# The high parts of layer 3's weights: converting transfers issued by GpSimd in place of ScalarE copies, with a new stage order

## The edit

The 16 chunks of layer 3 no longer get their high part from ScalarE. GpSimd issues a transfer for each chunk (`w_cast`) that reads the f32 weights once more from HBM and writes them as f16 to the place of the high part; it waits for what the copy waited for, the low part two chunks earlier, and the first two also for the load of layer 3's first part. The f32 chunk is still loaded as before, and the subtraction, still on GpSimd, waits for that load and for the converting transfer. Two semaphores, used in turn, count these transfers. The lists of stages of all four compute engines and the uses of the PSUM banks are put in a new order; the work of the other stages is the same. The diff, cut: the orders of TensorE, VectorE and the banks, and parts of those of ScalarE and GpSimd, are left out.

```diff
@@ -257,6 +257,7 @@
         ATT = "max shift exp sum rinv p"
         att = {n: tile_sems(n, ATT) for n in ("second", "media")}
         s_out = sem("stored")
+        s_cast = [sem(f"cast_{i}") for i in range(SHIFT)]
 
         s_high, s_split = ({n: sem(f"weights_{what}_{n}") for n in split_of} for what in ("high", "split"))
 
@@ -275,10 +276,8 @@
 
             if n == 1:
                 eng.wait_ge(s_w1[3 + min(i // GU_CHUNKS, NI // 2)], 16)
-            elif n == 2:
+            else:
                 eng.wait_ge(s_w2[1 + i * CHUNK // (WM_O - WM_Q)], 16)
-            else:
-                eng.wait_ge(s_w3[sum(i >= first for first in W3_CHUNKS[1:])], 16)
             if i >= SHIFT:
                 eng.wait_ge(s_split[n], i - SHIFT + 1)
             elif n == 2:
...
@@ -1113,99 +1112,83 @@
             l1_rows(1, 1)
             l1_cpv(0, 0)
             l1_cpv(0, 1)
-            w_high(2, 2)
             l1_x2T(1)
             l1_squares(0, 2)
             l1_cq(1)
             l1_rows(0, 2)
             l1_x3T(0)
-            w_high(3, 0)
+            w_high(2, 2)
             l1_cs(1, 0)
-            w_high(3, 1)
+            l1_cs(1, 1)
+            l1_cpT(1, 0)
...
-            l1_cs(1, 1)
-            w_high(2, 5)
-            l1_tanh(0, 0)
-            l1_cpT(1, 0)
-            l1_tanh(0, 1)
             l1_cpT(1, 1)
             l1_cpv(1, 0)
+            l1_tanh(0, 1)
             l1_cpv(1, 1)
             l1_squares(1, 2)
-            w_high(3, 2)
             l1_rows(1, 2)
             l1_tanh(0, 2)
+            w_high(2, 5)
             l1_x3T(1)
             w_high(2, 6)
             w_high(2, 7)
+            l1_tanh(1, 0)
+            l1_tanh(1, 1)
+            l1_tanh(1, 2)
             w_high(2, 8)
             w_high(2, 9)
-            l1_tanh(1, 0)
-            w_high(3, 3)
-            w_high(2, 10)
-            l1_tanh(1, 1)
-            w_high(3, 4)
-            l1_tanh(1, 2)
             m_q(2, 0, 0)
             m_q(2, 0, 1)
-            w_high(3, 5)
-            w_high(3, 6)
...
@@ -1630,9 +1613,22 @@
                 pool.wait_ge(filled[n], v)
                 spread_cross(nc.gpsimd, g, c).then_inc(s1[g][f"k{c}"], 1)
 
+            def w_cast(i):
+
+                if i < SHIFT:
+                    pool.wait_ge(s_w3[0], 16)
+                else:
+                    pool.wait_ge(s_split[3], i - SHIFT + 1)
+                at = WM_Q + i * CHUNK
+                pool.dma_start(split_parts(3, i)[0], A["w3"][:, at:at + CHUNK]).then_inc(s_cast[i % SHIFT], 16)
+
             def w_low(n, i):
                 hi, lo = split_parts(n, i)
-                pool.wait_ge(s_high[n], i + 1)
+                if n == 3:
+                    pool.wait_ge(s_w3[sum(i >= first for first in W3_CHUNKS[1:])], 16)
+                    pool.wait_ge(s_cast[i % SHIFT], 16 * (i // SHIFT + 1))
+                else:
+                    pool.wait_ge(s_high[n], i + 1)
                 nc.gpsimd.tensor_tensor(lo, loaded_chunk(n, i), hi, ALU.subtract).then_inc(s_split[n], 1)
 
 
@@ -1645,73 +1641,89 @@
             l1_rsqrt(0, 0)
             l0_rsqrt(1)
             w_low(1, 0)
-            l1_rsqrt(1, 0)
             w_low(1, 1)
             w_low(1, 2)
+            l1_rsqrt(1, 0)
             w_low(1, 3)
+            w_low(1, 4)
             l1_spread(0)
-            w_low(1, 4)
             w_low(1, 5)
+            l1_cspread(0, 0)
             w_low(1, 6)
             w_low(1, 7)
+            w_low(1, 8)
             l1_spread(1)
-            l1_cspread(0, 0)
             l1_rsqrt(0, 1)
-            w_low(2, 0)
             l1_cspread(0, 1)
...
             l1_cspread(1, 0)
-            w_low(1, 11)
             l1_rsqrt(0, 2)
-            w_low(1, 12)
             w_low(1, 13)
             w_low(1, 14)
+            w_low(2, 2)
+            w_low(1, 15)
+            w_cast(0)
+            w_low(1, 16)
+            w_cast(1)
+            w_low(2, 3)
             w_low(3, 0)
-            w_low(2, 2)
-            w_low(2, 3)
-            w_low(1, 15)
             w_low(3, 1)
+            l1_rsqrt(1, 2)
             w_low(2, 4)
-            w_low(1, 16)
-            l1_rsqrt(1, 2)
+            w_low(1, 17)
+            w_cast(2)
             w_low(2, 5)
-            w_low(1, 17)
             w_low(2, 6)
             w_low(3, 2)
+            m_rsqrt(2, 0, 0)
+            w_cast(3)
             w_low(2, 7)
+            w_cast(4)
+            w_low(3, 3)
+            w_cast(5)
+            w_low(3, 4)
+            w_cast(6)
+            w_low(3, 5)
             w_low(2, 8)
+            m_rsqrt(2, 1, 0)
+            w_cast(7)
+            w_low(3, 6)
+            w_cast(8)
             w_low(2, 9)
-            m_rsqrt(2, 0, 0)
-            w_low(2, 10)
-            w_low(3, 3)
-            w_low(3, 4)
-            m_rsqrt(2, 1, 0)
-            w_low(2, 11)
-            w_low(3, 5)
-            w_low(2, 12)
-            w_low(3, 6)
             w_low(3, 7)
             w_low(3, 8)
+            w_cast(10)
+            w_cast(9)
+            w_low(2, 10)
             w_low(3, 9)
+            w_low(3, 10)
+            w_cast(11)
+            w_low(2, 11)
+            w_cast(12)
+            w_low(2, 12)
             w_low(2, 13)
             m_rsqrt(2, 0, 1)
+            w_low(3, 11)
             w_low(2, 14)
+            m_rsqrt(2, 1, 1)
             w_low(2, 15)
-            w_low(3, 10)
-            m_rsqrt(2, 1, 1)
-            w_low(3, 11)
             m_rsqrt(3, 0, 0)
+            w_cast(13)
             w_low(3, 12)
             w_low(3, 13)
             m_rsqrt(3, 1, 0)
+            w_cast(14)
+            w_cast(15)
             w_low(3, 14)
+            w_low(3, 15)
             m_rsqrt(3, 0, 1)
```

More of the change, by code:

```diff
@@ L704, in _ @@
             l0_scores(0)
+            l0_gate_x(0)
             l0_scores(1)
-            l0_gate_x(0)
+            setup_rope(0)
             l0_probs(0)
-            l1_ckv(1)
             l0_read(0)
-            setup_rope(0)
+            m_k(2, 0, 0)
+            l0_gate(0)
             l0_probs(1)
-            l0_gate(0)
             l0_read(1)
-            m_k(2, 1, 0)
-            setup_shares(0)
             l0_gate_x(1)
             l0_gate(1)
+            m_v(2, 1, 0)
+            setup_shares(0)
+            l1_ckv(0)
+            m_k(2, 1, 0)
+            m_v(2, 0, 0)
+            l1_xT(0)
             m_v(2, 1, 1)
[L719 to L722, removed]
             l1_qk(0, 0)
             l1_qk(0, 1)
+            l1_qT(0, 0)
             l1_v(0)
-            l1_qT(0, 0)
+            l1_qT(0, 1)
+            l1_ckv(1)
             l1_xT(1)
-            l1_qT(0, 1)
-            m_v(2, 1, 0)
+            l1_s(0, 0)
             l1_qk(1, 0)
-            l1_s(0, 0)
             l1_s(0, 1)
+            l1_v(1)
             l1_qk(1, 1)
-            m_v(2, 0, 0)
-            l1_v(1)
             m_k(2, 0, 1)
+            l1_pT(0, 0)
+            m_k(2, 1, 1)
+            l1_pT(0, 1)
             l1_qT(1, 0)
-            l1_pT(0, 0)
-            l1_pT(0, 1)
-            l1_qT(1, 1)
             l1_pv(0, 0)
@@ L744, in _ @@
             l1_dense(0, 1)
+            l1_qT(1, 1)
             l1_s(1, 0)
@@ L751, in _ @@
             l1_cs(0, 0)
+            l1_pT(1, 1)
             l1_cs(0, 1)
-            l1_pT(1, 1)
             l1_pv(1, 0)
@@ L782, in _ @@
             l1_gu(1, 2)
+            m_xT(2, 0)
             l1_down(1, 0)
-            m_xT(2, 0)
             l1_down(1, 1)
@@ L788, in _ @@
             m_q(2, 0, 1)
+            m_s(2, 0, 0)
             m_xT(2, 1)
-            m_s(2, 0, 0)
             m_s(2, 0, 1)
+            m_v(3, 0, 1)
             m_q(2, 1, 0)
-            m_k(3, 0, 0)
             m_q(2, 1, 1)
+            m_s(2, 1, 0)
             m_pT(2, 0, 0)
-            m_s(2, 1, 0)
-            m_pT(2, 0, 1)
             m_s(2, 1, 1)
             m_pv(2, 0, 0)
+            m_pT(2, 0, 1)
+            m_v(3, 1, 0)
+            m_v(3, 1, 1)
             m_pv(2, 0, 1)
-            m_v(3, 0, 0)
+            m_wo(2, 0, 0)
             m_pT(2, 1, 0)
-            m_wo(2, 0, 0)
+            m_wo(2, 0, 1)
             m_pT(2, 1, 1)
-            m_wo(2, 0, 1)
             m_pv(2, 1, 0)
             m_pv(2, 1, 1)
-            m_k(3, 1, 1)
+            m_k(3, 0, 0)
             m_wo(2, 1, 0)
@@ L811, in _ @@
             m_wo(2, 1, 1)
[L812 to L815, removed]
+            m_k(3, 1, 1)
             m_w1(2, 0, 0)
             m_k(3, 0, 1)
+            m_x2T(2, 1)
+            m_w1(2, 0, 1)
             m_w1(2, 1, 0)
@@ L821, in _ @@
             m_w1(2, 1, 1)
+            m_k(3, 1, 0)
             m_w2(2, 1, 0)
             m_xT(3, 0)
-            m_k(3, 1, 0)
             m_w2(2, 1, 1)
+            m_v(3, 0, 0)
             m_q(3, 0, 0)
@@ L834, in _ @@
             m_pT(3, 0, 0)
-            m_v(3, 1, 0)
             m_pv(3, 0, 0)
@@ L839, in _ @@
             m_pv(3, 0, 1)
+            m_wo(3, 0, 0)
             m_pT(3, 1, 0)
-            m_wo(3, 0, 0)
             m_wo(3, 0, 1)
```

(200 more changed lines are left out.)

## The program it belongs to

```python
def L0(hidden_states, memory, W_mem, W_gate, b_gate, norm_w):      # D = 256
    memory_proj = einsum('bme,de->bmd', memory, W_mem)
    attn = softmax(einsum('bnd,bmd->bnm', hidden_states, memory_proj) / sqrt(D))
    memory_context = einsum('bnm,bmd->bnd', attn, memory_proj)
    gate = sigmoid(einsum('bnf,df->bnd', concat([hidden_states, memory_context]), W_gate) + b_gate)
    return rmsnorm(hidden_states + gate * memory_context, norm_w)

def L1(x, encoder_outputs, token_type_ids, position_ids, ...):     # two experts, v and l, by token
    h = rms_norm(x, ln_in_w)
    q, k, v = expert_qkv(h)                                        # rotary on q and k, 16 heads of 16
    x = x + expert_dense(causal_attention(q, k, v))
    x = x + cross_attention(rms_norm(x), encoder_outputs) @ cdense_w   # 16 heads of 8
    h = rms_norm(x)
    return x + expert_down(silu(expert_gate(h)) * expert_up(h))    # inner width 688

def L2_and_L3(x, media, media_mask, ...):                          # each with weights of its own
    q = layernorm(x) @ Wq                                          # 256 -> 1024, 16 heads of 64
    k, v = split(media @ Wkv)                                      # 128 -> 2 x 1024
    x = x + tanh(attn_gate) * (softmax(mask(q @ k.T / 8)) @ v) @ Wo
    return x + tanh(ff_gate) * gelu(layernorm(x) @ W1) @ W2        # 256 -> 1024 -> 256
```

## Baseline

| | before |
|---|---|
| time, median of 3 runs (lowest to highest) | 185.0 us (184.86 to 185.09) |
| time of the profiled execution | 186.35 us |
| its span, slowest core (all cores 182.0 to 184.5) | 184.5 us |
| TensorE matmul busy | 161.2 us (87%) |
| VectorE busy | 121.0 us (66%) |
| ScalarE busy | 120.4 us (65%) |
| GpSimd busy | 93.7 us (51%) |
| granted TensorE clock, medians of the two dies | 0.999 and 1.000 |
| chain that ended last, by engine | PE 60%, DVE 14%, ACT 10%, issue 6%, POOL 5%, DMA 2% |

### Profiler output for the unedited kernel

One profiled execution on the slowest core, in us unless ns is written; L12 is line 12 of the kernel. 1 busy time (PEld: TensorE's weight loads), 2 busy tenths in 40 slices (PEclk: granted clock), 3 DMA queues, 4 the chain that ended last, 5 costly groups with the idle time before them and its releaser, 6 DMA issues.

```text
span 184.5 us, 4598 instructions; the slowest of 8 cores (182.0 to 184.5 us)
## 1 busy us (share of the span) xinstructions
PE 161.2 (87%) x1780; PEld 125.1 (68%) x1780; DVE 121.0 (66%) x269; ACT 120.4 (65%) x358; POOL 93.7 (51%) x92
## 2 busy tenths in 40 slices
PE   0899989899858766969999999999999999978893
PEld 0687876367224333948796787789799986967792
DVE  0062368998889818776779695757647687567631
ACT  2245778578779877746460369969886598973440
POOL 8910368496995898977793143546305300042000
PEclk9999999999999999999999999999999999999999
DMA  5999999999900180000048400000000000000001
GB/s 90 293 333 322 334 338 357 318 343 334 299 24 0 43 306 0 4 0 0 4 124 281 169 4 0 4 0 5 0 4 0 4 0 4 0 4 0 4 0 57
DMA packets 4196, 20.30 MB, mean 110 GB/s; under 512 B 592, under 2 KB 1488, under 8 KB 2512
## 3 DMA queue, kind: packets, MB, share of 16 engines
q1 hardware_dynamic: 4176, 20.02, 33.4%
HBM read 19.75 MB, written 0.26 MB: 109 GB/s over the span
## 4 chain that ended last, share of the span: by engine, by line
PE 60%; DVE 14%; ACT 10%; issue 6%; POOL 5%; DMA 2%; SPq 0%; POOLq 0%; ACTq 0%
PE bank_C L373 16%; PE bank_A L373 11%; PE bank_D L373 10%; PE bank_B L373 10%; ACT e L946 5%; POOL wA L1636 3%; PE bank_A L650 2%; DMA cst<-in_constants 2%; DVE e L1351 2%; DVE mx L1333 2%; DVE k L323 2%; POOL wB L1636 1%; PE bank_A L502 1%; DVE mx L1336 1%; PE bank_C L502 1%
## 5 line engine op out<-in xcount | busy, mean ns | idle before, releaser
L1636 POOL TENSOR_TENSOR wA<-wA 128x512 f16<-128x512 f32 x34 | 40.9, 1214 | 37.8 <-ACT wA L862 31.5
L1636 POOL TENSOR_TENSOR wB<-wB 128x512 f16<-128x512 f32 x16 | 19.6, 1231 | 9.9 <-ACT wB L862 9.8
L1600 POOL TENSOR_TENSOR stats<-stats,neghalf 128x1 f32<-128x1 f32 x16 | 9.1, 569 | 12.8 <-DVE stats L1226 12.0
L1351 DVE TENSOR_TENSOR e<-e,mx 128x512 f32<-128x512 f32 x16 | 12.5, 784 | 0.5
L862 ACT ACTIVATE wB<-wB 128x512 f16<-128x512 f32 x16 | 10.1, 636 | 3.6 <-POOL wB L1636 3.6
L373 PE MATMUL bank_A<-wB,at 128*128 128x256 f16 x96 | 11.6, 272 | 0.0
L1410 DVE CAST wA<-wA 128x512 f16<-128x512 f32 x18 | 10.1, 585 | 1.5 <-POOL wA L1636 1.5
L946 ACT ACTIVATE e<-bank_A,mx 128x64 f32<-128x64 f32 x32 | 9.5, 329 | 1.5 <-DVE mx L1336 1.5
L862 ACT ACTIVATE wA<-wA 128x512 f16<-128x512 f32 x16 | 10.1, 637 | 0.5 <-POOL wA L1636 0.4
L373 PEld LDWEIGHTS bank_A<-wB,at 128*128 128x128 f16 x96 | 9.2, 98 | 1.3 <-issue 0.4
L1605 POOL TENSOR_SCALAR stats<-stats 128x1 f32<-128x1 f32 x8 | 2.5, 307 | 14.5 <-ACT pT L878 14.4
(11 more groups left out here) (335 smaller groups left out, 460.1 us busy)
## 6 DMA issues: line engine op xcount, KB each, us to landing
wB<-in_w SPq DMA_DIRECT2D x5, 1024.0 KB, 31.8
wA<-in_w SPq DMA_DIRECT2D x5, 1024.0 KB, 16.9
wA<-in_w SPq DMA_DIRECT2D x2, 1536.0 KB, 11.4
wA<-in_w SPq DMA_DIRECT2D x1, 1792.0 KB, 27.3
wA<-in_w SPq DMA_DIRECT2D x2, 512.0 KB, 9.0
w<-in_w_gate SPq DMA_DIRECT2D x1, 512.0 KB, 6.4
wB<-in_w SPq DMA_DIRECT2D x1, 512.0 KB, 7.6
w<-in_w SPq DMA_DIRECT2D x1, 512.0 KB, 9.7
```

What stands on the lines that cost most here:

```text
L1351: nc.vector.tensor_tensor(heads(e[c][g][:]), heads(e[c][g][:]), mx[c][g][:, 0, :].unsqueeze(2).broadcast_to([P, NH // NC, S]), ALU.mult).t ...
L1600: nc.gpsimd.tensor_tensor(stats[g][:, 9:10], stats[g][:, 8:9], neghalf[:], ALU.pow).then_inc(sems["r"], 1)
L1636: nc.gpsimd.tensor_tensor(lo, loaded_chunk(n, i), hi, ALU.subtract).then_inc(s_split[n], 1)
```

## Expected

TensorE was taken as the limit nearly everywhere from 5 to 165 us. Terms -2.6 + 1.1 = -1.5 us gave 183.5 us, range 180.0 to 188.0; faster 0.58, same 0.12, slower 0.30.

## On the chip

The edit cost 8.9% of the run time.

The changed kernel is slower: the ratio to the kernel before is 1.0886 (95% interval 1.0850 to 1.0921), against a forecast of about 0.992. Two of its four runs were disturbed on one die (208.7 and 209.1 us) and are left out of the ratio; the others took 201.44 and 201.68 us, beside 185.05 us before.

A forecast was written before the change was run, and what follows sets the result against it.

The forecast's parts named there:

- Where TensorE's gaps are: TensorE limits nearly everywhere from 5 to 165 us; gaps a new order could close lie in layer 1 and late layer 3.
- The gain from removing the copies: Removing 16 ScalarE copies: 1 to 2 us in layer 1, about 0.6 us on layer 3's last copies, nothing between.
- a chain of three subtractions from 71.39 to 74.8 us: Layer 1: ScalarE's exponentials start at 75.41 us only after three GpSimd subtractions, with ScalarE held at a layer-3 copy.
- the gain in layer 1: From 65 to 82 us, ScalarE no longer standing at a layer-3 copy that waits for GpSimd's subtractions: 1 to 2 us.
- GpSimd's free time: GpSimd has 9 us free from 82 to 104 us, so the added load is mostly absorbed there.
- the issue: Each of 16 issues takes GpSimd 0.4 to 1.2 us, 6 to 19 us in all.
- the landing: A quarter of a megabyte lands in about 3.8 us; a subtraction often stands one or two instructions behind its transfer.
- a loss of 1.1 us: Cost of the added GpSimd load, mostly absorbed; 3 to 8 us of issues stand ahead of layer 2's second root.
- its strongest way to the other side: Issues above 1.2 us and landing waits hold GpSimd's queue; layers 2 and 3 roots 1 to 2 us late: about 188 us.

## Looking back

### Why the prediction was wrong, step by step

**The measured outcome and its main cause.** The kernel went from 185.05 to about 201.6 us. The main cause is GpSimd's issuing of the 16 transfers: with the stage orders of the kernel before, 16 such transfers that nobody waits for made it 10.9 us slower, and the real ones, in place of the copies, 13 us. In the traces many of VectorE's operations that work within SBUF stand still while GpSimd goes through subtractions, or issues with subtractions right behind them, without a pause (the two multiplies that read PSUM behind each transpose kept their 0.40 us), and TensorE stands behind them.

**Where TensorE's gaps are.** The prediction put TensorE as the limit from 5 to 165 us. That holds for the kernel before, and it is why the loss was large: an engine that works 21.7 of 22 us (from 82 to 104 us) has no slack for a VectorE operation that stands 2 to 4 us in front of it. In the changed kernel it worked 10.13 of the 16 us from 104 to 120 us.

**The gain from removing the copies (forecast 1.6 to 2.6 us, of which 1 to 2 us in layer 1) had the wrong sign.** This is the first step that failed. It rested on ScalarE standing at copies of layer 3, and on a chain of three subtractions from 71.39 to 74.8 us. Both were misreadings. In the kernel before, ScalarE stood 0.5 us in all ahead of its 16 copies of layer 3. Of the three subtractions only one belongs to layer 3, and the copy that waited for the last of them writes wB, so it is one of layer 2, which the change keeps:

```profile
74.87 0.63 ACT L862 ACTIVATE wB<-wB 128x512 f16<-128x512 f32 x1 [1.20 <-POOL wB L1636]
```

With layer 3's high parts made by nobody and the old orders kept, the stretch that holds this place, from the last but one root of layer 1 to the second root of layer 2, took 36.0 us, as before (from 68.12 to 104.14 us there): the gain in layer 1 was nothing. And behind it the kernel lost: it took 190.0 us instead of 185.2. The prediction took a ScalarE copy as a cost only, but the copies paced GpSimd. A subtraction behind a reciprocal root had to wait for its copy, and in that pause VectorE's multiply behind the root ran in 0.41 us. Without the pause the subtraction started first, and the multiply took 1.24 us, four more times than before, each time ahead of TensorE's transposes.

**GpSimd's free time was the wrong currency.** This is the step that failed most. The forecast was right on the issue (0.4 to 1.2 us each; measured 0.57 us in the median, 9.4 us in all) and near on the landing (3.8 us; measured 3.5 us in the median, 9.5 us at the longest, while three large loads ran). It then held the sum against the 9 us that GpSimd sat idle from 82 to 104 us, and booked a loss of 1.1 us, for which it gave no working; the 16 transfers cost 8.3 us on top of a kernel without high parts. VectorE used those idle microseconds. In the changed kernel the multiply behind a root stood through the issue and the subtraction that follow the root:

```profile
153.77 0.55 POOL L1583 TENSOR_TENSOR stats<-stats,neghalf 128x1 f32<-128x1 f32 x1 [6.62 <-DVE stats L1209]
...
154.27 0.60 POOL L1623 DMA_DIRECT2D wA<-in_w  x1
154.35 1.87 DVE L1397 TENSOR_SCALAR pT<-x,stats 128x256 f32<-128x256 f32 x1 [0.66 <-POOL stats L1583]
...
154.89 1.17 POOL L1632 TENSOR_TENSOR wA<-wA 128x512 f16<-128x512 f32 x1
```

It started 0.08 us behind the start of the issue and ended 0.16 us behind the end of the subtraction: 1.87 us for work of 0.41 us. Three of the eight multiplies took 1.87 us. The Trainium skill, page "SBUF — State Buffer", section on the two separate sides of SBUF, describes a pair of ports that VectorE and GpSimd share as "an exclusive lock, not a bandwidth split", held for a whole instruction by whichever starts first, where VectorE's instruction is in a two-port mode or reads two operands in SBUF. The 0.41 us beside an idle GpSimd and the 1.24 us where a subtraction had started 0.07 us earlier agree with that. The 1.87 us go beyond it: the multiply started beside the issue, 0.54 us ahead of the subtraction, and stood all the same. And a VectorE subtraction with both operands in SBUF that started beside a small GpSimd operation, which by that rule had to wait for its end, took its usual 0.42 us.

**Time, issue or traffic.** 16 small operations of 0.55 us in the median on GpSimd, put into the kernel before at the places of the transfers, cost 4.1 us; 16 converting transfers there cost 10.9 us. So about 4 us may be GpSimd's time, which moves its subtractions next to other VectorE operations. Where the other 6.8 us come from is argued from the traces, and no run shows it alone. What sets an issue apart from a small operation there is what VectorE does beside it when a subtraction follows at once. In the traces of all ten kernels, one core of each, of 18 casts, multiplies and two-operand operations within SBUF that started beside such an issue, 16 stood (the multiply of 0.41 us took 1.87 us each of eight times) and two took their usual time. Of 30 that started beside such a small operation, 29 took their usual time and one stood: the one of 0.42 us that took 3.84 us. Where nothing but the issue ran, since the subtraction behind it had to wait, the multiply took 0.41 us. Plain transfers that write as many bytes, at about the same pace but issued by SyncE, cost nothing (185.3 us, ratio 0.9992 to 1.0020), so traffic is at most what a conversion and the second half of the read would add. The same section of the Trainium skill says that transfers issued over the hardware path run at full speed beside VectorE; the run with SyncE agrees as far as it goes, as its transfers landed in 2.0 to 2.2 us in the median, beside 3.3 us for the converting ones.

**Waits for landing were seen and were not the main loss.** Subtractions waited 16.1 us for transfers in the changed kernel. The longest wait, 6.4 us, held the root at the start of layer 2's second tile by 5.3 us, and TensorE stood 5.9 us:

```profile
109.02 1.09 PE L649 MATMUL bank_D<-km,k 128*64 128x128 f32 x16
111.14 1.14 POOL L1632 TENSOR_TENSOR wA<-wA 128x512 f16<-128x512 f32 x1 [6.44 <-DMA wA<-in_w]
...
113.37 0.56 POOL L1583 TENSOR_TENSOR stats<-stats,neghalf 128x1 f32<-128x1 f32 x1
...
115.98 0.66 PE L446 MATMUL bank_D<-cst,pT 128*128 128x128 f32 x2 [5.87 <-DVE pT L1397]
...
116.99 1.98 PE L649 MATMUL bank_B<-km,k 128*64 128x128 f32 x16
```

But with this root moved ahead of the wait it began 4.5 us earlier and the kernel gained only 1 to 2 us, since VectorE then stood 4.99 us through a streak of issues and subtractions in the next stage. The prediction had this as its strongest way to the other side, with roots 1 to 2 us late and 188 us: the mechanism was right, both sizes (5.3 us for one root, 201.6 us in all) were not, and holding up VectorE was not in it.

**TensorE's clock, which the prediction left out.** Behind the 5.9 us of idle time, the 16 matmuls of L649 took 1.98 us instead of 1.09. TensorE was at the lower of its two levels there, 1.2 instead of 2.4 GHz (mean granted clock 0.50 from 116.9 to 119 us), and the mean granted clock of this core was 0.966 instead of 1.000. Its busy time for the same 1780 matmuls went from 161.2 to 166.9 us. With the new order and no high parts it was 163.7 us at a clock of 1.000, so about 3.2 us of this are the lower level, and 2.5 us came with the new order. The loss from 16 spare transfers holds some of the clock too: TensorE was busy 165.8 us there at 0.974, and 162.5 us at 0.991 with the small operations in their place.

**The new order** is the smallest part. With high parts made by nobody it costs 0.8 us against the old one (190.8 and 190.0 us), which is within the intervals of the two runs, with transfers 3.2 us (201.6 and 198.4 us). With the copies put back it took 196.2 us, but at places in ScalarE's list that I chose, and the trace shows ScalarE standing 2.44 us among them; how much of the 10.6 us is those places, and how much the new order, stays open.

**The ledger.** 185.2 to 190.0 us: the copies, and the pauses they gave, are gone (+4.9). 190.0 to 198.4 us: 16 transfers issued and awaited on GpSimd (+8.3). 198.4 to 201.6 us: the new order and its places for the transfers (+3.2). Taken in another order the steps would have other sizes. What stays open is how the 8.3 us divide between holding up VectorE, waiting for landing and the clock, since one feeds the other, and why VectorE nearly always stood from the start of an issue with a subtraction behind it and nearly never beside a small operation; a run with the transfers kept and a pause of GpSimd behind every root was not made.

### What to carry to other kernels

Idle time of GpSimd beside a busy VectorE was not free here. Before putting anything there, look for VectorE operations that take two or three times their usual length beside GpSimd's, and for what will then stand directly behind each handover from GpSimd to VectorE. A slow engine's wait can be what spaces GpSimd's work; taking the wait away can cost time, so try the change once with the work left out altogether before building a replacement. And look which instruction waits at the end of a chain before pricing its removal: the copy that waited here belonged to another layer. Plain transfers during compute cost nothing when SyncE issued them; for converting ones no run here tried another engine than GpSimd.

### What was not expected of the hardware

- An issue of a converting transfer occupies GpSimd for 0.57 us in the median. With a subtraction directly behind it, VectorE's multiply of 0.41 us took 1.87 us from its start beside the issue (eight of eight times); with a pause behind the issue it took 0.41 us (three of three). One operation of 0.69 us stood 4.99 us through two issues and three subtractions.
- A power of 128 x 1 numbers takes GpSimd as long (0.55 to 0.60 us), and VectorE's two-operand subtraction ran beside it in 0.42 us with a GpSimd subtraction following; once, beside a root, it stood 3.84 us.
- A converting transfer of 128 KB written landed in 3.5 us in the median and in 9.5 us at the longest, beside three loads that move 2.6 MB together. The 16 of them took 8.6% of the 16 DMA engines' span for 2.1 MB, the plain loads 30.7% for 20.0 MB: 2.7 times as much for a byte written.

```profile
q1 hardware_dynamic: 4176, 20.02, 30.7%
q0 software_dynamic: 2304, 2.10, 8.6%
```
